# A decoder layer's cross-attention output projection: 12 chunks of 128 rows in place of 16 heads of 96

**Profile.** One profiled execution on the slowest core, in us unless ns is written; L12 is line 12 of the kernel. 1 busy time (PEld: TensorE's weight loads), 2 busy tenths in 40 slices (PEclk: granted clock), 3 DMA queues, 4 the chain that ended last, 5 costly groups with the idle time before them and its releaser, 6 DMA issues.

```text
span 381.2 us, 6652 instructions
## 1 busy us (share of the span) xinstructions
PE 366.4 (96%) x2069; PEld 303.7 (80%) x2069; DVE 274.0 (72%) x443; ACT 226.3 (59%) x324; POOL 107.9 (28%) x165
## 2 busy tenths in 40 slices
PE   7889998999999999999999999999999999999994
PEld 6669745788887888888878888888888888888883
DVE  1468784997699679687897697768986896644422
ACT  1386557665865676356765864466667763576710
POOL 7485502030306121404160306013523060003000
PEclk9999999999999999999999999999999999999999
DMA  7710001000011002000020011000200000001000
GB/s 189 195 61 3 3 0 55 7 0 2 1 42 57 3 0 69 31 2 0 5 92 0 0 40 58 0 0 0 97 0 0 10 27 0 0 11 46 0 2 7
DMA packets 8470, 10.63 MB, mean 28 GB/s; under 512 B 2820, under 2 KB 6460, under 8 KB 8452
## 3 DMA queue, kind: packets, MB, share of 16 engines
q1 hardware_dynamic: 7310, 9.30, 8.0%
q10 hardware_dynamic: 1142, 1.09, 1.1%
HBM read 10.08 MB, written 0.25 MB: 27 GB/s over the span
## 4 chain that ended last, share of the span: by engine, by line
PE 85%; issue 5%; DMA 4%; DVE 2%; ACT 1%; SPq 1%; POOL 0%; DVEq 0%; POOLq 0%
PE sc L1232 34%; PE acc L1232 32%; PE mx L1232 16%; DMA ctx_nat<-in_ctx_dram 3%; PE mx L1317 2%; DVE max_part L1000 1%; SPq L426 1%; DMA q_hi<-max_row 1%; ACT p_full L769 0%; DVE p_lo L1017 0%; PE sc L1465 0%; ACT cn_hi L728 0%; ACT ct_hi L721 0%; PE sc L1542 0%; ACT p_hi L774 0%
## 5 line engine op out<-in xcount | busy, mean ns | idle before, releaser
L769 ACT ACTIVATE p_full<-sc 125x896 f32<-125x896 f32 x95 | 87.4, 920 | 104.7 <-PE sc L1232 104.5
L1017 DVE TENSOR_TENSOR p_lo<-p_full,p_hi 125x896 fp32r<-125x896 f32 x95 | 109.8, 1156 | 18.8 <-ACT p_hi L774 17.6
L1000 DVE TENSOR_REDUCE max_part<-mx 128x1 f32<-128x500 f32 x147 | 96.0, 672 | 17.2 <-PE mx L1232 15.5
L774 ACT ACTIVATE p_hi<-sc 125x896 fp32r<-125x896 f32 x95 | 86.7, 912 | 0.0
L1232 PE MATMUL acc<-p_hi,cn_hi 125*97 125x448 f32 x192 | 72.6, 378 | 0.0
L1232 PE MATMUL sc<-q_hi,ct_hi 97*125 97x448 f32 x192 | 72.2, 376 | 0.2 <-DMA q_hi<-max_row 0.2
L1232 PE MATMUL sc<-q_hi,ct_lo 96*125 96x448 f32 x192 | 70.7, 368 | 0.0
L1232 PE MATMUL sc<-q_lo,ct_hi 96*125 96x448 f32 x192 | 70.2, 365 | 0.0
L1232 PE MATMUL acc<-p_lo,cn_hi 125*97 125x448 f32 x192 | 70.1, 365 | 0.0
L1232 PE MATMUL acc<-p_hi,cn_lo 125*97 125x448 f32 x192 | 70.1, 365 | 0.0
L1232 PE MATMUL mx<-ct_hi,q_hi 96*128 96x500 f32 x154 | 61.7, 401 | 2.6 <-DVE max_part L1000 2.0
(11 more groups left out here) (235 smaller groups left out, 383.4 us busy)
## 6 DMA issues: line engine op xcount, KB each, us to landing
ctx_nat<-in_ctx_dram SPq DMA_DIRECT2D x8, 562.5 KB
rsum_all<-rsum_dram SPq DMA_DIRECT2D x7, 336.0 KB, 2.9
wq_nat<-in_L_xattn_Wq_dram ACTq DMA_DIRECT2D x1, 512.0 KB, 5.8
wo_nat<-in_L_xattn_Wo_dram SPq DMA_DIRECT2D x1, 512.0 KB, 9.7
wk_nat<-in_L_xattn_Wk_dram ACTq DMA_DIRECT2D x1, 384.0 KB, 7.3
wv_nat<-in_L_xattn_Wv_dram SPq DMA_DIRECT2D x1, 384.0 KB, 8.7
x_sb<-in_x_dram SPq DMA_DIRECT2D x2, 112.0 KB
ffn_int<-in_L_ffn_w_gate_dram SPq DMA_DIRECT2D x1, 192.0 KB, 7.1
```

The lines of the kernel that those rows point to most:

```text
L769: act.activation(p_full[t % 2][:].rearrange("k (s q) -> k s q", s=2), sc[t % 2][0:KP, :, 0:QH], ACT.Exp)
L774: act.activation(p_hi[t % 3][:].rearrange("k (s q) -> k s q", s=2), sc[t % 2][0:KP, :, 0:QH], ACT.Exp).then_inc(phi_ready, 1)
L1000: dve.tensor_reduce(max_part[:, j, c:c + 1], mx[at % 2][:, 0:KC], AX.X, ALU.max).then_inc(mx_freed, 1)
L1017: dve.tensor_tensor(p_lo[t % 3][:], p_full[t % 2][:], p_hi[t % 3][:].bitcast(F32), ALU.subtract).then_inc(plo_ready, 1)
```

**Starting point.**

- time, median of 3 runs: 382.64 us (382.54 to 383.35)
- profiled execution, its own time: 382.97 us
- span of the profile: 381.2 us
- PE (TensorE matmul) busy: 366.4 us, 96%
- DVE (VectorE) busy: 274.0 us, 72%
- ACT (ScalarE) busy: 226.3 us, 59%
- POOL (GpSimd) busy: 107.9 us, 28%
- chain that ended last: PE 85%, issue 5%, DMA 4%, DVE 2%

**Task.**

```
x: (8, 56, 128)   context: (8, 1500, 96)   16 heads of 64
q = x @ Wq;  k = context @ Wk;  v = context @ Wv
attn = softmax(q k^T / 8)                      # per head, 56 x 1500
out  = (attn @ v).merge_heads() @ Wo + bo      # (8, 56, 128)
x    = layernorm(x + out)
```

**Patch.** The 16 heads of 96 rows (1536 rows) are laid out as 12 chunks of 128 rows. Four heads (r = 0 to 3) fill three chunks: heads with r = 0 and r = 3 stay on partitions 0 to 95 of a chunk, the rows of r = 1 and r = 2 are divided and fill the other partitions. The weights are first copied into a part of `q_all` that is still free, and six DMAs pack them into `wvo`. For each sequence but the last, GpSimd multiplies the heads of r = 1 and r = 2 in place in `u`, four DMAs of SyncE's program move their rows into `u_norm`, and GpSimd writes the others there directly. For the last sequence VectorE writes all pieces itself, 12 instructions in place of 2. New semaphores order the packing, the moves and the projection.

```
+OUT_K = C * H // 128
+PACKED = [(0, 0, 96, 0, 0), (1, 64, 32, 0, 96), (1, 0, 64, 1, 0), (2, 0, 64, 1, 64), (2, 64, 32, 2, 96), (3, 0, 96, 2, 0)]
+MOVED = [move for move in PACKED if move[0] in (1, 2)]
...
-        wvo = sb("wvo", [C, H, D])
+        wvo = sb("wvo", [128, OUT_K, D])
...
+        wvo_heads = q_all[:].rearrange("c b q -> c (b q)")[:, 4 * Q:4 * Q + H * D].rearrange("c (h d) -> c h d", d=D)
...
-        u_norm = sb("u_norm", [C, H, 2, SLOT])
+        u_norm = sb("u_norm", [128, OUT_K, 2, SLOT])
...  SyncE, before the loop
+            for i in range(2):
+                for par in range(2):
+                    after(sp, "act", ("wvo", (i, par)))
+            for r, row, rows, c, at in PACKED:
+                sp.dma_start(wvo[at:at + rows, c::3, :], wvo_heads[row:row + rows, r::4, :]).then_inc(wvo_packed, 16)
...  SyncE, at the end of each sequence's work
                 sp.dma_start(rsum_all[:], rsum_dram.ap().broadcast_to([C, Q])).then_inc(rall_landed, 16)
+                sp.wait_ge(moves_ready, b + 1)
+                for r, row, rows, c, at in MOVED:
+                    sp.dma_start(u_norm[at:at + rows, c::3, par, 0:S],
+                                 u[row:row + rows, :].rearrange("c (k r i) -> c r k i", r=4, i=S)[:, r]).then_inc(moved, 16)
...  GpSimd, normalize
-                for n in range(4):
-                    heads = slice(H // 4 * n, H // 4 * (n + 1))
-                    last = pool.tensor_tensor(u_norm[:, heads, par, 0:S],
-                                              u[0:C, :].rearrange("c (h i) -> c h i", h=H)[:, heads],
-                                              rsum_all[:].rearrange("c (h i) -> c h i", h=H)[:, heads], ALU.mult)
+                u_heads = u[0:C, :].rearrange("c (k r i) -> c r k i", r=4, i=S)
+                r_heads = rsum_all[:].rearrange("c (k r i) -> c r k i", r=4, i=S)
+                for r in (1, 2):
+                    last = pool.tensor_tensor(u_heads[:, r], u_heads[:, r], r_heads[:, r], ALU.mult)
+                last.then_inc(moves_ready, 1)
+                for r, c in ((0, 0), (3, 2)):
+                    last = pool.tensor_tensor(u_norm[0:C, c::3, par, 0:S], u_heads[:, r], r_heads[:, r], ALU.mult)
                 last.then_inc(unorm_ready, 1)
...  ScalarE, other_heads_copy (writes q_all) and collect (writes u)
+                act.wait_ge(wvo_packed, 16 * len(PACKED))
...
+                if not (isinstance(b, int) and b == 0):
+                    act.wait_ge(moved, 16 * len(MOVED) * b)
...  VectorE, last sequence
-                dve.tensor_tensor(u_norm[:, 8 * half:8 * half + 8, 1, 0:S],
-                                  u[0:C, QH * half:QH * half + QH].rearrange("c (h i) -> c h i", i=S),
-                                  acc[0:C, half, 0:QH].rearrange("c (h i) -> c h i", i=S), ALU.mult).then_inc(last_norm, 1)
+                u_heads = u[0:C, QH * half:QH * half + QH].rearrange("c (k r i) -> c r k i", r=4, i=S)
+                r_heads = acc[0:C, half, 0:QH].rearrange("c (k r i) -> c r k i", r=4, i=S)
+                for r, row, rows, c, at in PACKED:
+                    dve.tensor_tensor(u_norm[at:at + rows, 6 * half + c:6 * half + 6:3, 1, 0:S], u_heads[row:row + rows, r],
+                                      r_heads[row:row + rows, r], ALU.mult).then_inc(last_norm, 1)
...  TensorE, output "out"
-                    for h in range(H):
-                        if last_pair and h % 8 == 0:
-                            pe.wait_ge(last_norm, h // 8 + 1)
-                        last = mm(dst[:, 0:D], u_norm[:, h].rearrange("c p s -> c (p s)"), wvo[:, h],
-                                  h == 0 and not last_pair, h == H - 1)
+                        pe.wait_ge(moved, 16 * len(MOVED) * (B - 1))
+                    if not last_pair:
+                        pe.wait_ge(wvo_packed, 16 * len(PACKED))
+                        pe.wait_ge(moved, 16 * len(MOVED) * (2 * pair + 2))
+                    for n in range(OUT_K):
+                        half, c, k = n // 6, n % 6 // 2, n % 2
+                        at = 6 * half + 3 * k + c
+                        if last_pair and k == 0:
+                            pe.wait_ge(last_norm, 6 * half + 2 * c + 2)
+                        last = mm(dst[:, 0:D], u_norm[:, at].rearrange("c p s -> c (p s)"), wvo[:, at],
+                                  n == 0 and not last_pair, n == OUT_K - 1)
```

More of the change, by code:

```diff
@@ L359, in program @@
         rall_landed = sem("rall_landed")
+        wvo_packed = sem("wvo_packed")
+        moves_ready = sem("moves_ready")
+        moved = sem("moved")
         unorm_ready = sem("unorm_ready")
@@ L674, in vo_copy @@
             def vo_copy(i, par):
-                dst = wvo[:, 8 * i:8 * i + 8, :].rearrange("p (n two) d -> p two n d", two=2)[:, par]
+                dst = wvo_heads[:, 8 * i:8 * i + 8, :].rearrange("p (n two) d -> p two n d", two=2)[:, par]
                 src = bank(("wvo", (i, par)))[0:C, :].rearrange("p (n d) -> p n d", n=4)
@@ L1690, in _ @@
                 if what == "out":
-                    pe.wait_ge(last_norm, 2)
+                    pe.wait_ge(last_norm, 12)
                     keep_warm(10)
```

**Predicted.** TensorE, 96% busy, was taken to bound the kernel. A gain of 3.5 us (2.6 us in the loop, 0.87 us behind it), less 0.4 us of stall, gave 379.5 us, range 378.4 to 382.0 us.

**After the run.** Faster: a run takes 0.7% less time than it did.

The changed kernel takes 380.36 us (median of 20 runs) beside 383.38 us for the kernel before in the same sessions (median of 20). The ratio is 0.993 with a 95% interval of 0.9909 to 0.995, so 1.9 to 3.5 us are gone. The profiled spans are 381.2 and 378.0 us.

The account below looks back on a forecast made before the run.

Parts of the forecast that it names:

- A matmul over 128 rows: Projection: the twelve fuller matmuls were counted at the old 0.22 us a head, with no extra cost.
- Gain in the loop: Projection of three pairs in the loop: four fewer matmuls give 0.87 us per pair, 2.6 us.
- Gain behind the loop: Last projection, where TensorE sets the pace: another 0.87 us goes, provided VectorE keeps ahead.
- if VectorE keeps ahead: Behind the loop: 12 multiplies of 112 columns at 0.25 us, 3 us from 365.04, done near 368.0, before TensorE's last matmuls.
- Packing of the weights: Setup: should hide, with weights ready at 29.0 us and the copies reusing their staging place starting at 49.5 us.
- the danger: Each sequence's new transfers: issued from about 152.0 to 153.6, landing at 156.5, just when the projection wants to start, 156.45.
- 0.4 us of stall: TensorE's wait for the moves before the projections: 0.4 us allowed in all, as a small part of the gain.
- The two terms behind the allowance: Moves: four issues in a row at 0.4 us each, then a landing of 2.9 us like that of the denominators.
- The strongest way to the other side: Moves land 1.5 us later; TensorE waits 4.5 us over three pairs against 3.5 us gain: 383.6 us; chance of slower 0.07.

**Why the prediction was right.**

The main cause of the gain is the number of matmuls on the engine that bounds the kernel. The projection of a pair is 12 matmuls in place of 16, each of the same 0.22 us, and TensorE is busy for 96% of the span, so what leaves its stream shortens the span. The projection fell from 3.49 to 2.60 us in the loop. With four chunks computed twice the gain was gone (ratio 0.998 to the kernel before, interval 0.9957 to 1.0009). With four heads merely left out of the old kernel, and none of the packing, the span was 377.9 us beside 378.0 us for the changed one, and up to the end of the last projection its trace is 0.34 us ahead, so that is the most that packing, moves and small multiplies cost.

- **A matmul over 128 rows was taken to cost what one over 96 costs.** It does: 275 ns is the median record of both, and the weight loads have 192 ns in both. The Trainium skill, "TensorE: Matmul & The Clock Gate", section "LDWEIGHTS (loading the stationary operand)", states that a load's time goes by columns and not by rows; the trace agrees, 192 ns with 96 rows and with 128.
- **Gain in the loop: 0.87 us per pair, 2.6 us, was forecast.** It was 0.89 us per pair, 2.67 us. All of it reached the end of the loop but for 0.5 us in the sixth sequence. There the old kernel's trace had once a VectorE subtraction of 1.52 us where every other sequence of both traces in which the two engines meet has 2.0 to 2.1 us. This subtraction runs against a subtraction of GpSimd; alone it takes 1.08 us. Three variants of the changed kernel have one such short subtraction each, in other sequences, so it is a matter of how the two fell in that run and not of the change.
- **Gain behind the loop: 0.87 us was forecast if VectorE keeps ahead.** Counted from VectorE's first multiply to the first matmul behind the projection (365.04 to 369.83 before, 362.92 to 366.92 after) it was 0.79 us. The twelve small multiplies were priced at 0.25 us each and took 0.27 us (median), 3.40 us for all in place of 3 us, so the last was done 0.60 us before TensorE was: VectorE is barely ahead. With four heads left out of the old kernel, and its two large multiplies kept, the same stretch took 3.90 us beside 4.00, so the small ones cost about the 0.1 us that is missing. The Trainium skill, "VectorE: DVE Perf Modes", section "The TRN2 errata — SBUF-src ops pay a fixed extra latency per instruction", gives (N + 151)/0.96 ns for a float32 addition of two tensors, and says that it holds at N of 512 and 2048. As an estimate for the multiplications here, which are shorter and read one input from PSUM, it gives 274 ns for the 112 columns of a piece and 624 ns for the 448 of the old ones, against 267 and 601 ns measured (medians). It is near enough, and its fixed part, paid twelve times in place of twice, fits the 3.40 us for twelve pieces beside 1.20 us for two halves.
- **Packing of the weights was expected to hide.** It does: it is issued from 29 to 33 us, its place is needed again at 49.6 us, and the first sequence's maxima go out at 59.86 us, 59.87 before.
- **The moves were called the danger, with 0.4 us of stall allowed.** The trace shows no stall. The two terms behind the allowance were both mis-sized, in opposite directions: an issue took 0.66 us, not 0.4, and a landing 2.1 us, not 2.9. So the forecast that they land just when the projection starts was nearly right by cancellation. With four dummy transfers put ahead of them TensorE waited 2.1 us in each pair. By that run the rows of the changed kernel are there at 156.06 us, 0.2 us before the first weight load that reads them and 0.4 us before the first matmul. The strongest way to the other side, moves 1.5 us later and a time above that of before, was therefore a real one: 2.7 us later took 390.62 us, a ratio of 1.017.
- **The allowance of 0.4 us made the total come out for the wrong reason.** Forecast were 3.1 us, from 382.64 to 379.5. The spans differ by 3.2 us: 2.67 from the loop's projections, 0.79 behind the loop, 0.2 from a gap on VectorE that closed, less the 0.5 us by which the old trace was lucky. The gap lay in the layernorm behind the last projection, between the aggregate of the statistics and the step after it, and was 0.24 us long before the change; it is also there with four heads left out of the old kernel. It is missing in all four traces of the changed code; its cause stays open, and the forecast had no such term. The timed gain, 1.9 to 3.5 us, holds the forecast of 3.1. The time itself, 380.36 us, lies 0.9 us above the 379.5 forecast, mostly because the kernel before took 383.38 us in these sessions and not the 382.64 us that the forecast started from.

**What to carry to other kernels.**

Where TensorE bounds the kernel, count matmuls and fill their contraction rows: four in sixteen matmuls removed by filling 128 rows in place of 96 gave back 0.22 us each here. The price is data movement, and it costs nothing only if it lands before its reader comes. So write down when the last transfer is issued, add the landing time that the trace shows, and compare with the reader's start, which for the operand of a weight load is that load and not the matmul: here 0.2 us were left. A difference of half a microsecond between two single traces can be one lucky overlap; look for it sequence by sequence before a cost is put down to the change.

**What the runs showed of the hardware that was not expected.**

- A wait on the engine that bounds the kernel can cost more than its length. In the run with late moves TensorE's idle time was 6.4 us, but after two of the three waits of 2.1 us the granted clock went from 1.00 to 0.50 (1.2 GHz) and the projection took 4.2 and 4.3 us in place of 2.6; after the other it stayed at 1.00 and took 2.7 us.
- The transfers with short rows were not slow: rows of 224 bytes, 28 or 56 KB per transfer within on-chip memory, landed in 2.0 and 2.1 us, beside 2.9 us for the 336 KB of the denominators, which come from DRAM. No run has the same transfer in long rows. Their issue was the larger surprise, 0.66 us on the queue beside 0.3 us for the spreading of the denominators.
- The VectorE subtraction took 1.08 us alone. Beside GpSimd's subtraction it took 2.0 to 2.1 us as a rule and 1.3 to 1.5 us now and then; in the one such case of the kernel before, GpSimd's four took 4.58 us in place of 3.73. What decides which engine is held up more stays open. The Trainium skill, "GPSIMD Engine Reference", section "Specifications", states that GpSimd's interfaces to on-chip memory are shared with VectorE, with contention where a VectorE instruction has two inputs there, as this one has; the rows agree, and give the size.
